# Where cross-attention's TensorE loop ends, and where tile 0 of the next layer is turned

## The edit

The loop's body is cut at another place: it now begins with the value projection and ends with the scores, and runs for t from 2 to T-2, so that the last tile's key and query projections and scores, and `weigh` of the tile before it, are inside it. Behind the loop tile 0's normalised rows are turned after the last scores, into bank 1 (until now between the last key and query projections, into bank 0). The value projection of the last tile, the output product of T-2, `weigh` of T-1 and the first steps of the next layer change places, and ScalarE's and VectorE's instructions are put in an order to match. No product is added or left out.

```diff
--- before.py
+++ after.py
@@ -535,17 +535,21 @@
                     pe.wait_ge(s_colc, 1)
                     turn(1)
                     pe.wait_ge(s_ow, 16)
-                    def tile_step(t):
+                    def attend(t):
                         project_k(t + 1)
                         project_q(t + 1)
                         weigh(t, t + 1)
                         scores(t + 1)
-                        project_v(t + 1, t + 1)
-                        turn(t + 2)
-                        output(t)
-
-                    tile_step(0)
-                    with pe.Fori(1, T - 2) as t:
+
+                    def tile_step(t):
+                        project_v(t, t)
+                        turn(t + 1)
+                        output(t - 1)
+                        attend(t)
+
+                    attend(0)
+                    tile_step(1)
+                    with pe.Fori(2, T - 1) as t:
                         tile_step(t)
 
                     def turn_weights(n0, n1):
@@ -558,23 +562,16 @@
                                                            w_raw[0:r, src:src + m], ident[0:r, 0:r])
                             last.then_inc(s_wt, 1)
 
-                    project_k(T - 1)
-                    pe.wait_ge(s_sh, T - 1)
-                    rest.turn_xn(0)
-                    project_q(T - 1)
-                    weigh(T - 2, T - 1)
-                    rest.wait_xnT(0)
-                    scores(T - 1)
+                    rest.turn_xn(0, None, 1)
+                    project_v(T - 1, T - 1)
                     pe.wait_ge(s_load, 16 * 5)
-                    pe.wait_ge(s_oc, T - 1)
                     rest.project_qk(0, None)
-                    project_v(T - 1, T - 1)
-                    rest.project_v(0, None)
+                    output(T - 2)
                     pe.wait_ge(s_sh, T)
                     rest.scores(0, 0)
-                    output(T - 2)
+                    weigh(T - 1, None)
+                    rest.project_v(0, None)
                     rest.turn_xn(1, 1)
-                    weigh(T - 1, None)
                     rest.values(0)
                     pe.wait_ge(s_oc, T)
                     rest.project_qk(1, None)
@@ -679,18 +676,18 @@
 
                     spread_k(T - 1)
                     rest.normalise_n(0)
-                    rest.copy_xn(0)
                     copy_q(T - 1)
                     copy_o(T - 2)
+                    rest.copy_xn(0, 1)
                     exp(T - 1)
+                    copy_v(T - 1)
                     rest.copy_qk(0)
-                    copy_v(T - 1)
+                    rest.normalise_n(1)
                     act.wait_ge(s_clear, 3)
+                    rest.exp(0)
                     rest.copy_v(0)
-                    rest.normalise_n(1)
-                    rest.exp(0)
+                    copy_o(T - 1)
                     rest.copy_xn(1)
-                    copy_o(T - 1)
                     rest.copy_qk(1)
                     rest.copy_oT(0)
                     rest.copy_v(1)
@@ -882,12 +879,12 @@
                     fin.begin(0)
                     fin(nc.vector.tensor_tensor(reach[:], reach[:], q_top[:], ALU.mult))
                     dve.sem_inc(s_reach, 1)
+                    watch_context(T - 1)
+                    add_residual(T - 2)
+                    take_stats(T - 2)
                     rest.take_max(0, 0)
                     rest.subtract_max(0)
-                    watch_context(T - 1)
                     rest.turn_exp(0)
-                    add_residual(T - 2)
-                    take_stats(T - 2)
                     rest.divide(0)
                     dve.wait_ge(s_hb, 1)
                     fin(nc.vector.tensor_reduce(tops[0:XP, 1:2], bank45[0:XP, 0, 0:2], AX_X, ALU.max))
@@ -1177,7 +1174,7 @@
 
         SpParts = namedtuple("SpParts", "steps last settle")
         PoolParts = namedtuple("PoolParts", "residual steps")
-        PeParts = namedtuple("PeParts", "scores turn_xn wait_xnT project_qk values project_v turn_o output steps last recount settle")
+        PeParts = namedtuple("PeParts", "scores turn_xn project_qk values project_v turn_o output steps last recount settle")
         ActParts = namedtuple("ActParts", "normalise_n copy_xn copy_qk copy_v exp grid_x copy_oT steps last recount")
         DveParts = namedtuple("DveParts", "begin take_max subtract_max turn_exp divide steps last settle")
 
@@ -1320,15 +1317,12 @@
                                                    f_hq[:, c * P:c * P + m], ident[:])
                     last.then_inc(done, 1)
 
-                def wait_xnT(t):
-                    pe.wait_ge(s_n_xc, t + 1)
-
-                def turn_xn(t, shifted=None):
+                def turn_xn(t, shifted=None, to=0):
                     if shifted is not None:
                         pe.wait_ge(s_a_sh, shifted)
                     pe.wait_ge(s_n_xn, t + 1)
                     for k in range(KD):
-                        last = nc.tensor.transpose(bank[0][:, k * P:(k + 1) * P], n_xn[:, k * P:(k + 1) * P],
+                        last = nc.tensor.transpose(bank[to][:, k * P:(k + 1) * P], n_xn[:, k * P:(k + 1) * P],
                                                    ident[:])
                     last.then_inc(s_n_xt, 1)
 
@@ -1464,7 +1458,7 @@
                     pe.wait_ge(s_f_hq, at + T)
                     pe.wait_ge(s_f_out, at + T)
 
-                return PeParts(scores, turn_xn, wait_xnT, project_qk, values, project_v, turn_o, output, steps, last, recount, settle)
+                return PeParts(scores, turn_xn, project_qk, values, project_v, turn_o, output, steps, last, recount, settle)
 
             def act_parts(act, at):
                 def shifts_for(t):
@@ -1494,9 +1488,9 @@
                                          ACT.Identity, bias=n_shift[:, bass.ds(t - at, 1)],
                                          scale=n_rstd[:, bass.ds(t - at, 1)]).then_inc(s_n_xn, 1)
 
-                def copy_xn(t):
+                def copy_xn(t, at_bank=0):
                     act.wait_ge(s_n_xt, t + 1)
-                    nc.scalar.copy(n_xnT[:], turned(bank[0][:, :], KD)).then_inc(s_n_xc, 1)
+                    nc.scalar.copy(n_xnT[:], turned(bank[at_bank][:, :], KD)).then_inc(s_n_xc, 1)
 
                 def exp(t):
                     act.wait_ge(s_a_sh, t + 1)
```

## What the kernel has to compute

```python
def _xattn(query, ctx, w_q, w_k, w_v, w_o):      # 16 heads of 64, causal
    q, k, v = split_heads(query @ w_q), split_heads(ctx @ w_k), split_heads(ctx @ w_v)
    scores = jnp.einsum('bhqd,bhkd->bhqk', q, k) * 64 ** (-0.5)
    scores = scores + (1.0 - mask)[None, None, :, :] * -10000.0
    out = jnp.einsum('bhqk,bhkd->bhqd', jax.nn.softmax(scores, axis=-1), v)
    return merge_heads(out) @ w_o

def reference(x, ctx, ...):
    x = x + _xattn(_layernorm(x), ctx, ...)
    x = x + _attn(_layernorm(x), Wq, Wk, Wv, Wo, bo)        # causal self-attention, 16 heads of 16
    x = x + _ffn(_layernorm(x), w_gate, w_up, w_down)       # fp4 block-quantised, 256 to 704 to 256
    return x
```

## The kernel as it stood

| | |
|---|---|
| median of 3 runs | 548.64 us (547.88 to 550.78) |
| the profiled execution | 551.36 us, its span 549.6 us |
| TensorE products / weight loads | busy 528.6 us (96%) / 430.2 us (78%) |
| VectorE | busy 447.4 us (81%) |
| ScalarE | busy 207.2 us (38%) |
| GpSimd | busy 45.1 us (8%) |
| the chain that ended last | TensorE 52%, issue 30%, VectorE 11%, ScalarE 3% |

### Profiler output for the unedited kernel

One profiled execution on the slowest core, in us unless ns is written; L12 is line 12 of the kernel. 1 busy time (PEld: TensorE's weight loads), 2 busy tenths in 40 slices (PEclk: granted clock), 3 DMA queues, 4 the chain that ended last, 5 costly groups with the idle time before them and its releaser, 6 DMA issues.

```text
span 549.6 us, 19501 instructions
## 1 busy us (share of the span) xinstructions
PE 528.6 (96%) x8248; PEld 430.2 (78%) x8248; DVE 447.4 (81%) x863; ACT 207.2 (38%) x410; POOL 45.1 (8%) x84
## 2 busy tenths in 40 slices
PE   8998999999999999999889899999999999999877
PEld 8777987889877898878867768777777777777656
DVE  5666989898889898898654598888898888888774
ACT  2232323323233232333143644544554544544221
POOL 6001000000000000000200111111111110111000
PEclk9999999999999999999899999999999999999889
DMA  7982322133220122201400000000000000000000
GB/s 269 386 205 76 95 90 75 20 95 89 77 77 5 72 77 77 77 12 65 138 18 4 2 1 13 10 1 8 10 10 10 10 10 10 10 10 11 11 11 23
DMA packets 25774, 31.09 MB, mean 57 GB/s; under 512 B 14608, under 2 KB 22672, under 8 KB 23696
## 3 DMA queue, kind: packets, MB, share of 16 engines
q1 hardware_dynamic: 25744, 30.68, 17.4%
HBM read 28.57 MB, written 2.10 MB: 56 GB/s over the span
## 4 chain that ended last, share of the span: by engine, by line
PE 52%; issue 30%; DVE 11%; ACT 3%; POOL 2%; DMA 1%; SPq 0%; POOLq 0%; DVEq 0%; ACTq 0%
PE bank L488 11%; PE bank L457 11%; PE bank L466 10%; PE bank L513 10%; PE bank L504 4%; ACT x_oT L631 3%; DVE f_xn L1651 2%; POOL f_rstd L1257 2%; DVE f_work L1660 1%; PE bank L1344 1%; DVE f_amax_x L1794 1%; DVE f_xn L1833 1%; PE bank L1370 1%; DMA xwk<-in_L_xattn_w_k_dram 1%; DVE f_work L1669 1%
## 5 line engine op out<-in xcount | busy, mean ns | idle before, releaser
L488 PE MATMUL bank<-xwv,x_xcT 128*128 128x512 f32 x128 | 59.0, 603 | 2.8 <-issue 1.9
L457 PE MATMUL bank<-x_xcT,xwq 128*128 128x128 f32 x512 | 61.4, 279 | 0.0
L466 PEld LDWEIGHTS bank<-x_xcT,xwk 128*128 128x128 f32 x512 | 59.5, 192 | 2.1 <-issue 1.0
L466 PE MATMUL bank<-x_xcT,xwk 128*128 128x128 f32 x512 | 59.9, 275 | 1.0 <-ACT x_xcT L612 0.8
L457 PEld LDWEIGHTS bank<-x_xcT,xwq 128*128 128x128 f32 x512 | 60.1, 196 | 0.0
L513 PE MATMUL bank<-xwo,x_oT 128*128 128x256 f32 x256 | 58.1, 380 | 0.0
L1344 PE MATMUL bank<-wdT,f_hqT 128*128 128x256 f32 x192 | 49.1, 409 | 4.5 <-DVEq L1676 3.4
L513 PEld LDWEIGHTS bank<-xwo,x_oT 128*128 128x128 f32 x256 | 47.4, 190 | 6.0 <-issue 0.2
L647 ACT COPY x_k_blocks<-bank 64x512 f32<-64x512 f32 x32 | 18.6, 581 | 86.0 <-PE bank L466 85.8
L1344 PEld LDWEIGHTS bank<-wdT,f_hqT 128*128 128x128 f32 x192 | 37.3, 201 | 10.6 <-ACT f_hqT L1487 3.8
L488 PEld LDWEIGHTS bank<-xwv,x_xcT 128*128 128x128 f32 x128 | 23.1, 189 | 28.0 <-issue 24.6
(11 more groups left out here) (159 smaller groups left out, 936.3 us busy)
## 6 DMA issues: line engine op xcount, KB each, us to landing
x_ctx_slab<-in_ctx_dram SPq DMA_DIRECT2D x16, 1028.0 KB, 4.9
out_dram<-f_out SPq DMA_DIRECT2D x16, 128.0 KB, 1.7
xall<-in_x_dram SPq DMA_DIRECT2D x1, 1280.0 KB, 14.8
x_first_keys<-in_ctx_dram SPq DMA_DIRECT2D x16, 80.0 KB, 5.3
xwk<-in_L_xattn_w_k_dram SPq DMA_DIRECT2D x1, 1024.0 KB, 4.9
xwq<-in_L_xattn_w_q_dram SPq DMA_DIRECT2D x1, 1024.0 KB, 7.0
xwv<-in_L_xattn_w_v_dram SPq DMA_DIRECT2D x1, 1024.0 KB, 9.1
xwo<-in_L_xattn_w_o_dram SPq DMA_DIRECT2D x1, 1024.0 KB, 13.1
```

The source lines that it names most:

```text
L457: last = nc.tensor.matmul(bank67[:, j // 4, (j % 4) * P:(j % 4 + 1) * P], xwq[:, k, j * P:(j + 1) * P], xcT[:, k, :], start=(k == 0), stop ...
L466: last = nc.tensor.matmul(bank[2 + j // 4][:, (j % 4) * P:(j % 4 + 1) * P], xwk[:, k, j * P:(j + 1) * P], xcT[:, KD + k, :], start=(k == 0 ...
L488: last = nc.tensor.matmul(bank45[:, half, :], xcT[:, KD + k, :], xwv[:, k, half * 512:(half + 1) * 512], start=(k == 0), stop=(k == KD - 1))
```

## Timing with the edit

Run time went down by 0.78%.

| | before | after |
|---|---|---|
| median of 6 runs each | 548.26 us (547.37 to 550.78) | 545.14 us (543.38 to 546.35) |
| ratio after to before | | 0.9922, 95% interval 0.9901 to 0.9943 |
| the profiled execution's span | 549.6 us | 544.6 us |
| mean granted clock of the profiled execution | 0.990 | 0.997 |

The kernel became faster, by 4.3 us as the ratio has it (3.1 to 5.4), by 3.1 us as the medians have it. In the kernel after, L1325 turns the next layer's normalised rows, L1388 projects its queries and keys, L1376 is its value product (`rest.values`), L1364 the feed-forward's gate and up products; the lines of cross-attention up to L513 keep their numbers.

The account below looks back on a forecast made before the run. TensorE was taken as the bound where the change acts; gaps of 1.98 + 1.58 + 1.54 = 5.1 us, less 0.9 us of new costs, gave 4.2 us, 548.6 to 544.4 us, with 8 in 10 between 541.8 and 548.0.

Parts of the forecast that it names:

- The wait of 1.98 us: Behind the loop, TensorE waits 1.98 us for ScalarE's normalised tile 0; the new order should remove all of it.
- The slow query projection, 5.32 us for 3.74: Behind the loop, the query projection after the wait takes 1.58 us more than in the loop; this should go.
- The break of 1.54 us in the last scores: Behind the loop, the last scores break for 1.54 us, taken for instructions arriving late; this should go.
- 0.4 us of such breaks come elsewhere: Expected cost of about 0.4 us where instructions come late at other places.
- A new wait of 0.5 us ahead of tile 0's values: Tile 0's values now stand behind VectorE's maximum, subtraction and turn after the last residual: about 0.5 us lost.
- The strongest way to the other side: Loop's jump back, exposed behind the short scores, costs 0.6 us in 13 passes, 7.8 us, ending at 552.2; slower 0.08.

## Looking back

### Why the prediction was right, and which of its terms was mis-sized

The main cause of the gain is the place of one transposition: tile 0's normalised rows were turned between the last key and query projections, where TensorE stood still 1.98 us for them and the projection behind ran part of its time at half the clock; behind the last scores the rows have long been there. With the loop cut at its old place and all else as in the kernel after, it took 545.57 us; with the turn then put back between the two projections, 549.31 us. With the turn moved alone, in the old loop and nearly the old order, it took 545.8 us against 549.58 us, a ratio of 0.9938 (0.9918 to 0.9957), where the whole change has 0.9922 (0.9901 to 0.9943).

- **The wait of 1.98 us goes.** Right: the turn, at 274.36 us, comes 4.1 us after ScalarE has written the rows (270.24 us), and TensorE goes from the key to the query projection without a break.
- **The slow query projection, 5.32 us for 3.74, goes.** Right, and its cause was the clock: the granted clock read 1.00 in the idle 2 us and 0.50 from 270.5 to 272 us, in the middle of the projection. With eight products of the identity, whose result nobody reads, put into the wait of the kernel before, the projection took 3.74 us at a clock of 1.00. The Trainium skill, in "TensorE: Matmul & The Clock Gate", section "What's actually happening", has activity release a throttle and an idle engine fall to 1.2 GHz; the trace agrees, with its 0.50 behind the wait. But a gap does not always bring a fall: 1.88 us of standstill at 50 us of the kernel before brought none. So the gain of this term, set down as 1.58 us in every run, is a matter of how often the clock falls, read by steps of 0.003 in the mean clock of a run: before 1.42 times on average (31 runs), with the turn moved alone 0.5 and with the loop's cut undone 0.6 times (10 runs each), in the kernel after 0.33 times (6 runs, timed earlier). That is 0.8 to 1.1 falls fewer at 1.6 us each, or 1.3 to 1.75 us, near the 1.58 us.
- **The break of 1.54 us in the last scores goes, and 0.4 us of such breaks come elsewhere.** The break went, but the 0.4 us are the term that was mis-sized: no row gave that figure, and 0.84 us came. TensorE's breaks with nothing to wait for add up to 1.88 + 1.54 + 0.76 = 4.18 us before and 0.89 + 1.35 + 0.28 + 0.96 = 3.48 us after, so the net gain is 0.7 us where 1.1 us were set down: 0.36 us more in the loop's first pass, 0.28 and 0.20 us more behind its exit. That instructions came late there, which the prediction assumed, the traces show: of the 20 such breaks in the six kernels profiled each ends 1.26 to 1.61 us after a packet of 16,384 bytes landed on the instruction queue, and in the loop's later passes there are neither breaks nor packets (before, none between 71.22 and 276.97 us); that this queue is TensorE's is read from this match. The breaks go with the place in the stream of instructions: in the kernel before the scores broke at a place that the eight products of the identity put in ahead moved by just as many. Moving the end of the loop moved the breaks within the loop's first pass and behind its exit. With the loop's cut alone undone the ratio was 0.9926 (0.9901 to 0.995), the same within the interval. The Trainium skill, in "Runtime: NRT & Kernel Launch", section "Instruction fetch mechanics", has instructions fetched in blocks of 16 KiB of 256 each, in sequence, and a taken branch outside the blocks at hand wait for one. The trace agrees on the blocks, with 20 packets of 16,384 bytes; no run here shows a wait at a jump, as the breaks of the first pass stand before the first jump back and the steady passes have none.
- **A new wait of 0.5 us ahead of tile 0's values.** Right: 0.55 us, for VectorE's transposed exponentials.
- **The strongest way to the other side, 0.6 us in each pass at the loop's jump back, which now stands behind the short scores.** It did not come, and no run shows such a price: a pass takes 17.03 us after and 17.04 us before, with the value projection 0.04 us behind the copy ahead of it.

The terms as measured, 1.98 for the wait + 1.3 to 1.75 for the clock + 0.7 for the instructions - 0.55 for the new wait, make 3.4 to 3.9 us; the ratio makes 4.3 us (3.1 to 5.4), the medians 3.1 us, the forecast was 4.2 us. That the two profiled spans differ by 5.0 us, more than the forecast, is luck in part: the kernel before had two falls of the clock near its end, far from the change, and the kernel after one at 304 us.

### What to carry to other kernels

Price a wait of TensorE in the middle of dense work together with the clock behind it: here 2 us of waiting cost 3.7 us by the medians, and the instruction that showed the loss (the query projection) was not the one that caused it. A transposition whose data come from another engine belongs behind the next long piece of independent work, into a bank that is free there. Don't count on a break with nothing to wait for to vanish when code moves: look for where it comes out again, in the first pass of a loop too.

### What the runs showed that was not expected

Filling TensorE's wait for tile 0's rows with eight products of the identity made the kernel slower, 553.05 us against 549.58 us, though the query projection behind the wait ran at full speed again: the next break, in the scores, grew from 1.54 to 3.37 us, since TensorE came 2.1 us sooner to instructions that landed at nearly the same time (276.69 and 276.97 us), and another break grew to 1.65 us. With each of the two the clock fell to half, so that two query projections of the next layer took 2.08 and 1.85 us for 1.16. A break of 1.53 us in the kernel with the turn moved alone also came with a fall (0.57 from 274 to 278 us), in five of its ten runs none was seen; a break of 1.60 us at 50 us of the same kernel came with none. And the kernel before varied from 547.11 to 551.84 us with the number of such falls, two of them, in the profiled run, at 510 and 525 us, far from the change.
